# Routing stage of a graph-transformer layer: the low parts of the experts' weights move from GpSimd to VectorE, behind the one-hot batches

### What does this kernel compute?

```python
probs = jax.nn.softmax(xf @ Wr + br, axis=-1)
vals, idx = jax.lax.top_k(probs, K)                     # K = 2 of E = 8 experts
cw = (jax.nn.one_hot(idx, E, dtype=x.dtype) * vals[..., None]).sum(axis=1)

def body(acc, params):
    W1e, b1e, W2e, b2e, cwe = params                    # 512x256 and 256x512
    h = jax.nn.relu(xf @ W1e + b1e)
    y = h @ W2e + b2e
    return (acc + cwe[:, None] * y, None)
out, _ = jax.lax.scan(body, jnp.zeros_like(xf), (W1, b1, W2, b2, cw.T))
```

### What does the change do?

VectorE makes the low part of weight b right behind the one-hot batch b, for the first eleven weights; of the last five, GpSimd makes three and VectorE two, after the permutation. The counter that gives a raw buffer free becomes one for each buffer. GpSimd has no low part left ahead of the end of the batches. ScalarE makes the first four high parts with a bias row behind each, then the other eight bias rows, then the other twelve high parts.

```diff
--- before.py
+++ after.py
@@ -2033,7 +2033,7 @@
         s_in6 = [sem(f"s_in6{s}") for s in range(RAWS)]
         s_small6 = sem("s_small6")
         s_hi6 = sem("s_hi6")
-        s_lo6 = sem("s_lo6")
+        s_lo6 = [sem(f"s_lo6{s}") for s in range(RAWS)]
         s_c6 = sem("s_c6")
         s_rows6 = sem("s_rows6")
         s_rows6c = sem("s_rows6c")
@@ -2047,6 +2047,17 @@
         loads = [(e1_hi, e1_lo, E1, n) for n in range(EXPERTS)] \
             + [(e2_hi, e2_lo, E2, (n + SHARED) % EXPERTS) for n in range(EXPERTS)]
 
+        LATE = range(len(loads) - SHARED, len(loads))
+        LATE_ON_GPSIMD, LATE_ON_VECTOR = LATE[:3], LATE[3:]
+        assert len(loads) - SHARED <= BATCHES
+
+        def low_weight(e, i):
+            hi, lo, w, n = loads[i]
+            e.wait_ge(s_hi6, i + 1)
+            e.tensor_tensor(lo[:, n, :, :].rearrange("p c n -> p (c n)"), rawm[i % RAWS][:, :],
+                            hi[:, n, :, :].rearrange("p c n -> p (c n)").bitcast(F32), ALU.subtract)\
+                .then_inc(s_lo6[i % RAWS], 1)
+
         with nc.Block() as block:
 
             @block.sync
@@ -2055,7 +2066,7 @@
                 e.dma_start(e2b_sb[:, :], e2b).then_inc(s_small6, 16)
                 for i, (_, _, w, n) in enumerate(loads):
                     if i >= RAWS:
-                        e.wait_ge(s_lo6, i - RAWS + 1)
+                        e.wait_ge(s_lo6[i % RAWS], i // RAWS)
                     e.dma_start(rawm[i % RAWS][:, :].rearrange("p (c n) -> p c n", n=w.shape[2]),
                                 w[n].rearrange("(c p) n -> p c n", p=P)).then_inc(s_in6[i % RAWS], 16)
 
@@ -2085,22 +2096,13 @@
                 e.affine_select(out=row_of[:, :, :], in_=row_of[:, :, :], compare_op=ALU.not_equal, fill=1.0,
                                 base=0, pattern=[[-1, EXPERTS], [0, P]], channel_multiplier=1).then_inc(s_c6, 1)
 
-                def low_weights(those):
-                    for i in those:
-                        hi, lo, w, n = loads[i]
-                        e.wait_ge(s_hi6, i + 1)
-                        e.tensor_tensor(lo[:, n, :, :].rearrange("p c n -> p (c n)"), rawm[i % RAWS][:, :],
-                                        hi[:, n, :, :].rearrange("p c n -> p (c n)").bitcast(F32), ALU.subtract)\
-                            .then_inc(s_lo6, 1)
-
-                low_weights(range(2))
                 e.wait_ge(s_rt, CHOSEN)
                 e.affine_select(out=choice[:, TILES - 1, :], in_=choice[:, TILES - 1, :], compare_op=ALU.is_ge,
                                 fill=float(EXPERTS), base=TAIL - 1, pattern=[[0, 2]], channel_multiplier=-1)\
                     .then_inc(s_tail, 1)
-                low_weights(range(2, len(loads) - SHARED))
                 e.wait_ge(s_perm, BATCHES)
-                low_weights(range(len(loads) - SHARED, len(loads)))
+                for i in LATE_ON_GPSIMD:
+                    low_weight(e, i)
 
             @block.tensor
             def _(e):
@@ -2145,12 +2147,19 @@
                           else e2b_rows[:, i - EXPERTS // 2, :])
                     e.activation(to, PBB[i % 4][:, :], ACT.Copy).then_inc(s_rows6c, 1)
 
-                for i, (hi, _, w, n) in enumerate(loads):
+                def high_weight(i):
+                    hi, _, w, n = loads[i]
                     e.wait_ge(s_in6[i % RAWS], 16 * (i // RAWS + 1))
                     e.activation(hi[:, n, :, :].rearrange("p c n -> p (c n)"), rawm[i % RAWS][:, :], ACT.Copy)\
                         .then_inc(s_hi6, 1)
-                    if i < EXPERTS // 2 + EXPERTS:
-                        bias_rows(i)
+
+                for i in range(RAWS):
+                    high_weight(i)
+                    bias_rows(i)
+                for i in range(RAWS, EXPERTS // 2 + EXPERTS):
+                    bias_rows(i)
+                for i in range(RAWS, len(loads)):
+                    high_weight(i)
 
             @block.vector
             def _(e):
@@ -2252,6 +2261,8 @@
                     e.wait_ge(s_one, 2 * b + 2)
                     e.tensor_tensor(vals[s][:, :, :, 1], is_tile[s][:, :, :], over(weight[:, t0:t0 + ONCE, half], HT),
                                     ALU.mult).then_inc(s_vals, 1)
+                    if b < len(loads) - SHARED:
+                        low_weight(e, b)
 
                 then(e.tensor_tensor(tile_past[:, :, :, :],
                                      tile_start[:, :].unsqueeze(1).unsqueeze(3).broadcast_to([1, 2, HT, EXPERTS]),
@@ -2264,6 +2275,8 @@
                 then(e.tensor_scalar(slot_tok[:, :], PL[:, :, :, 0].rearrange("p k t -> p (k t)"), float(N), None,
                                      ALU.add))
                 then(e.tensor_copy(slot_w[:, :], PL[:, :, :, 1].rearrange("p k t -> p (k t)")))
+                for i in LATE_ON_VECTOR:
+                    low_weight(e, i)
         F2.close()
         clear_semaphores()
 
```

### Where does the old version spend its time?

How to read it: one execution, slowest core, us unless ns; L and a number is a source line. 1 busy time by engine, 2 the same in 40 slices (tenths; PEclk the granted TensorE clock), 3 DMA queues, 4 the chain that set the end, 5 groups by cost and what they waited for, 6 DMA issues and landing times. The chain is left out here.

```text
span 3246.0 us, 44093 instructions
## 1 busy us (share of the span) xinstructions
PE 2803.4 (86%) x11444; PEld 1829.2 (56%) x11445; DVE 2233.2 (69%) x3546; ACT 683.6 (21%) x1191; POOL 2175.1 (67%) x2497
## 2 busy tenths in 40 slices
PE   4969999979968857988999999999998696799898
PEld 1538888836557736763433333343333594688687
DVE  9955555566576626867777777777777798566566
ACT  1003333301111102421001101010101363233333
POOL 0047777678888877757777777777777443566565
PEclk9879999989989978999999999999999656899999
DMA  3414444456656645437777777777777883577564
GB/s 105 126 52 150 153 154 152 137 192 224 208 179 218 238 137 173 133 105 233 227 224 232 232 229 226 226 231 229 229 225 208 223 297 104 175 265 247 164 207 150
DMA packets 283694, 618.40 MB, mean 191 GB/s; under 512 B 57670, under 2 KB 62799, under 8 KB 283624
## 3 DMA queue, kind: packets, MB, share of 16 engines
q0 software_dynamic: 120416, 316.67, 33.0%
q1 hardware_dynamic: 135656, 249.51, 22.7%
q10 hardware_dynamic: 27552, 51.39, 4.4%
HBM read 461.65 MB, written 161.39 MB: 192 GB/s over the span
## 5 line engine op out<-in xcount | busy, mean ns | idle before, releaser
L212 POOL DMA_INDIRECT rec_d<-rec,to x782 | 884.0, 1130 | 229.3 <-issue 223.9
L1602 POOL DMA_INDIRECT gathered<-y_d,table x834 | 808.0, 969 | 260.9 <-issue 149.7
L1615 PE MATMUL PA<-gathered,onehot 128*128 128x512 f32 x1668 | 828.0, 617 | 90.8 <-DMA gathered<-y_d,table 75.5
L1712 DVE TENSOR_TENSOR agg<-agg,PA 128x512 f32 x834 | 570.9, 685 | 255.6 <-PE PA L1615 188.6
L1615 PEld LDWEIGHTS PA<-gathered,onehot 128*128 128x128 f32 x1668 | 278.7, 189 | 549.8 <-DVE agg L1712 304.2
L2448 DVE TENSOR_TENSOR ZLm<-PTZm,ZHm 128x512 fp32r<-128x512 f32 x112 | 77.5, 692 | 153.5 <-ACT ZHm L2422 153.5
L206 POOL COPY to<-place_i 128x17 int32 (+3 forms) x72 | 17.7, 246 | 196.4 <-DVE place_i L607 172.1
L2337 POOL DMA_INDIRECT ZX<-zx_d,from_m x112 | 122.4, 1093 | 29.6 <-issue 21.8
L2377 PE MATMUL PHm<-e_hi,ZHm 128*128 x448 | 136.2, 304 | 3.4 <-DVE ZLm L2448 3.1
L1697 DVE TENSOR_TENSOR onehot<-PC,row_f 128x768 f32<-128x768 f32 x139 | 132.2, 951 | 0.0
L2377 PE MATMUL PHm<-e_hi,ZLm 128*128 x448 | 126.3, 282 | 0.0
(11 more groups left out here) (449 smaller groups left out, 6673.7 us busy)
## 6 DMA issues: line engine op xcount, KB each, us to landing
Qc<-q_d SPq DMA_DIRECT2D x14, 1792.0 KB, 16.8
Kc<-k_d SPq DMA_DIRECT2D x14, 1792.0 KB, 10.7
gathered<-y_d,table POOLq DMA_INDIRECT x834, 3.8
xn_d<-XN SPq DMA_DIRECT2D x49, 256.0 KB
q_d<-Q SPq DMA_DIRECT2D x49, 256.0 KB, 2.0
k_d<-K SPq DMA_DIRECT2D x49, 256.0 KB
v_d<-V SPq DMA_DIRECT2D x49, 256.0 KB, 2.1
XNc<-xn_d ACTq DMA_DIRECT2D x49, 256.0 KB, 5.9
```

The lines of the kernel that those rows point to most:

```text
L212: e.indirect_dma_start(dest, bass.IndirectOffsetOnAxis(to[s][0:rows, j:j + 1], 0), rec[s][0:rows, 2 * j:2 * j + 2], None).then_inc(scat.se ...
L1602: e.indirect_dma_start(gathered[t % 2][j][:, :], None, y_d, bass.IndirectOffsetOnAxis(table[:, GRP * t + j, 0:1], 0))\
L1615: e.matmul(PA[j][:, :], onehot[s][:, j, :], gathered[s][j][:, :], start=True, stop=True)\
L1712: e.tensor_tensor(rows, rows, PA[j][:, :], ALU.add).then_inc(f_add.sem, 1)
```

### How long did it take before?

| | us |
|---|---|
| median of three runs | 3245.24 |
| lowest and highest run | 3242.31, 3249.57 |
| time of the profiled execution | 3247.74 |
| its span in the profile | 3246.0 |
| PE busy (86% of the span) | 2803.4 |
| DVE busy (69%) | 2233.2 |
| POOL busy (67%) | 2175.1 |
| ACT busy (21%) | 683.6 |

### What did the forecast say?

VectorE's chain, then a GpSimd tail, bounds logits to first gather. Waits give back 20 us; subtractions cost 12.3, a longer TensorE wait 2.5; the tail saves 2.5: 8 us (0.25%), 3237 us, 8 in 10 between 3231 and 3243.

### Faster or slower?

Run time stayed within half a per cent, down by 0.26%.

The changed kernel takes 3238.15 us, the one before 3246.49 us (medians of 20 runs each, on the same chips): ratio 0.9974, 95% interval 0.9967 to 0.9981. That is 8.3 us, or 0.26%, faster. The profiled execution's span is 3238.8 us. Outside the routing block the two programs do the same.

A forecast was written before the change was run, and what follows sets the result against it.

The forecast's parts named there:

- the waits that go: About a dozen VectorE operations ahead of the first batches: 9.5 us before the count, 10.7 us after it, 20 us saved.
- Its reading: VectorE's chain ahead of the first batches: simple operations run long because VectorE waits for GpSimd's running subtraction to end.
- the eleven subtractions on VectorE: New low parts on VectorE: 1.22 us each, about 0.1 us overlapping, so eleven add 12.3 us.
- this wait, at the third one-hot batch: Third one-hot batch waits for the first batch's matmuls, behind TensorE's bias rows: about 2.5 us more than before.
- the tail: Last five low parts, three on GpSimd and two on VectorE: about 9 us instead of 11.54, 2.5 us saved.
- a smaller danger: TensorE stays at the lower clock because its batches come further apart, costing 2 to 3 us of the gain.
- Its strongest way to a slower program: Long VectorE operations stay long; subtractions add 12 us, tail gives back 2.5: 3255 us; chance of slower 0.05.

### Why was the prediction right: the waits that went, and what was paid for it?

The main cause of the 8.3 us: VectorE no longer waits for GpSimd's subtractions. In the routing block of the kernel before, ten operations of VectorE's chain ahead of and in the first one-hot batch ran 20 us longer in all than they do with GpSimd idle, for instance 2.65 us instead of 0.57 for a 128x392 operation and 2.27 us instead of 0.21 for a shift of 128x98. With the change all ten are short. That it is GpSimd's work, and not the weight loads, ScalarE or TensorE beside it, was shown by the changed kernel with eleven useless subtractions on GpSimd at the old places: the same operations grew again (2.14 and 1.94 us), and the program took 1.0018 of the time of the kernel before (interval 1.0008 to 1.0027) instead of 0.9974.

Point by point:

- The prediction took some 20 us for the waits that go, 9.5 ahead of the end of the count of each expert's members and 10.7 behind it. Measured: 9.55 us ahead of it, and 8.38 + 2.06 us behind it. It counted about a dozen operations where ten were long, and measured the shifts against a neighbour of 0.29 us; with GpSimd idle they take 0.21. Its reading, that an operation waits for the end of GpSimd's current subtraction, held, but was too wide. Which operations wait depends on their kind, on their inputs and on what GpSimd does: a reduction (0.56 us) never waited, and with GpSimd filling memory instead of subtracting, the operations with two inputs stayed short (0.57 us, 2.00 us for the scan) while copies, shifts and casts still waited, for a fill of about 1 us. The Trainium skill states the part on two inputs on the page "SBUF — State Buffer", section "Who interferes with whom": VectorE's second input comes over a read interface shared with GpSimd, so a two-input instruction contends with a GpSimd instruction that reads, and not with one that only writes. This case's traces agree in both halves (2.14 us beside subtractions, 0.57 us beside fills). The Trainium skill adds on the same page, section "Summary: rules for kernel authors", that the second of such a pair to issue is blocked until the first finishes. The trace of the kernel before agrees: the operation of 2.01 us ends at 2698.89 us, 0.43 us after the second of GpSimd's subtractions (2698.46).
- It priced the eleven subtractions on VectorE at 12.3 us, from one operation of the same shape elsewhere in the trace (1.22 us, less 0.1 us of overlap). Measured: 1.22 us each, 1.14 us from start to start, 12.5 us. With these eleven low parts taken off VectorE the block was 10.2 us shorter and not 12.5, since two of them lie in a wait for TensorE.
- It said that this wait, at the third one-hot batch, would grow by 2.5 us, because TensorE's bias rows (14 us from the count on) end only as much earlier as the count does. It grew from 0.99 to 3.03 us, 2.04 us.
- It took 2.5 us for the tail, the last five low parts behind the batches, which GpSimd and VectorE now share. Measured: 2.55 us; with these five all on GpSimd again, exactly this came back (14.35 us instead of 11.80 from the last batch to the gather), and 4.45 us of the block's 8.08 us gain stayed.
- It named as a smaller danger that TensorE, with its batches further apart, would stay at the lower clock, for 2 to 3 us. The danger was real and smaller. In the changed kernel's trace the clock did fall within the batches, but a batch's matmuls take 3.33 us at the half clock and a batch with a low part 3.57 us, so there it cost nothing. With the five late low parts on GpSimd again, the clock fell later and met the shorter last batches; with useless work on GpSimd, whether subtractions or fills, TensorE was at the half clock for all eleven batches with a low part. In each of these three runs VectorE waited 0.99 us in the last batch. That the changed kernel's profiled execution lost nothing here was luck: the first of these three runs has the same instructions up to the end of the batches.
- Its strongest way to a slower program, long operations that are not GpSimd's doing, is refuted by the changed kernel's trace, where they are short, and by the run with useless subtractions, where they are long again.

The sum: 20 us of waits given back, 12.5 us of new work and 2.0 us of a longer wait paid, 2.55 us from the tail, 8.1 us in the block; the program's medians differ by 8.3 us. In us, the interval of the ratio goes from 6.2 to 10.7, so that the two agree to 0.2 us is luck. Each of the four terms was measured by itself and came within half a us of its forecast.

### What carries over to other kernels?

Work on an engine that is off the critical path isn't free where it makes the critical engine wait: eleven subtractions of 2.35 us on GpSimd cost VectorE 20 us, more than the 12.5 us of doing them itself. Look for the same operation at two lengths in one trace, and for short operations that last about as long as one instruction of the neighbour; the price is most of one such instruction for each operation in the chain that must wait (1.4 to 2.1 us of 2.35 here), whether the operation takes 0.2 us or 2 us by itself, so a chain of short dependent operations loses most for its length. What stayed harmless on GpSimd beside such a chain were fills, which don't read, where the chain's operations have two inputs, and both fills and subtractions where they are reductions (0.56 us beside either).

### What did the runs show of the hardware that was not expected?

In the kernel with the five late low parts on GpSimd again, TensorE's granted clock fell from 1.00 to 0.50 in the middle of a steady series of batches, 1.81 us of matmuls in every 3.57 us, in a stretch of 6 us of which it was busy for 2.60, and it was back at 1.00 after 7 us of which it was busy for 6.76. It fell at another place in the changed kernel's own trace (0.57 from 2729 to 2737 us, 1.00 for the 20 us after). In the kernel with useless subtractions it stayed at 0.50 for 40 us of batches, busy for 9.3 of every 10 us, and rose only while the twelfth and the thirteenth batch ran without a break (busy 4.00 of 4 us, 0.63 on average, then 1.00). And GpSimd's subtraction of 128x1024 took 1.89 us where both inputs were the same zeros, 128x512 read twice, and 2.35 us with two different inputs; whether the shared address, the repeated read or the values make it shorter was not tried.
